# One vector-engine accumulator chain per head, later index lists, and reordered query and maximum work in a fused graph-attention and memory-layer kernel

### Which function is being tuned?

```python
x = x + graph_attention(layernorm(x), adj) # 4 heads of 32, mask adj (2048 x 2048), softmax over 2048, layernorm, gamma, beta
xn = layernorm(x)
q = (xn @ Wq).reshape(b, n, HEADS, DIM) * DIM ** (-0.5)
# product keys: 16 best of 128 in each of two halves, then the 16 best of their sums
scores, idx = jax.lax.top_k(sim, PK_TOPK)
final_scores, pk_idx = jax.lax.top_k(score, FINAL_TOPK)
final_indices = jnp.take_along_axis(index, pk_idx, axis=-1)
kv_scores = jax.nn.softmax(final_scores, axis=-1)
k = jnp.einsum('bnhk,bnhkd->bnhd', kv_scores, keys_table[ind])      # 16 gathered rows per token and head
v = jnp.einsum('bnhk,bnhkd->bnhd', kv_scores, values_table[ind])
sim = jnp.where(causal, jnp.einsum('bihd,bjhd->bhij', q, k), neg)
out = jnp.einsum('bhij,bjhd->bhid', jax.nn.softmax(sim), v)
x = x + out.transpose(0, 2, 1, 3).reshape(b, n, HEADS * DIM) @ Wo
```

### What was edited?

The two accumulators of two buffers each become one accumulator with four buffers. ACT no longer touches the sums: DVE opens a sum with row 0 (a multiply without an add), and adds rows 1 to 15 in one chain; the joining addition is gone. DVE also scales the 16 weights of a head, which ACT did. DVE's order within a step changes: the maximum of head h-2 stands between rows 0, 1 and 2; the choice of head h+2 ends at the end of the step; its indices are made only in step h+1, between rows 7 and 11, which is one step ahead of the gathers that need them (before: in step h, two ahead). The mask of the graph part is made one quarter in every step. The queries are computed two heads at a time in steps 0 to 3, and the similarities are moved to steps 0, 2, 5, 6.

```diff
@@ scalar engine
-            def weights(t, h):
-                act.wait_ge(idx_ready, nth(t, h))
-                nc.scalar.activation(wgt[:, w, :], wgt[:, w, :], ACT.Copy, scale=wrec[:, b:b + 1]).then_inc(w_ready, 1)
-            def start_sums(t, h):
-                act.wait_ge(w_ready, nth(t, h))
-                if not (isinstance(t, int) and t == 0 and h < 2):
-                    act.wait_ge(kv_ready, nth(t, h) + (BUFFERS - 2))
-                for k, to in ((0, acc[:, h % 2, :]), (1, acc_odd[:, h % 2, :])):
-                    act.wait_ge(row_in[k], nth(t, h) * 16)
-                    nc.scalar.activation(to, rows[:, k, :], ACT.Copy, scale=wgt[:, w, k:k + 1]).then_inc(started, 1)
@@ scalar engine, body
-                    if choose:
-                        weights(t, h + 2)
-                    if h == 0:
-                        for b in range(2):
-                            take_c(q_t[:, 4 * b:4 * b + 4, :].rearrange("p a b -> p (a b)"), p_c[:, :],
-                                   scale=float(D) ** -0.5)
+                    if h < MH // 2:
+                        take_c(q_t[:, 2 * h:2 * h + 2, :].rearrange("p a b -> p (a b)"), p_c[:, 0:2 * P],
+                               scale=float(D) ** -0.5)
...
-                    if h % 2 and (h < 4 or nxt):
-                        take_sim(t, (h + 3) // 2)
-                    if h < MH - 1 or nxt:
-                        start_sums(t, h + 1)
+                    if h in (0, 2) or nxt and h in (5, 6):
+                        take_sim(t, {0: 2, 2: 3, 5: 4, 6: 5}[h])
+                    if choose:
+                        choice_copies(t, h + 2)
@@ vector engine
+            def combine(t, h, k):
+                to = acc[:, h % SUMS, :]
+                dve.wait_ge(row_in[k], nth(t, h) * 16)
+                if k == 0:
+                    if not (isinstance(t, int) and t == 0 and h < SUMS):
+                        dve.wait_ge(kv_ready, nth(t, h) - (SUMS - BUFFERS))
+                    if weighed[0]:
+                        dve.wait_ge(dve_step, weighed[0])
+                    ins = nc.vector.tensor_scalar(to, rows[:, k, :], wgt[:, h, k:k + 1], None, ALU.mult)
+                else:
+                    dve.wait_ge(*done[0])
                     ins = nc.vector.scalar_tensor_tensor(to, rows[:, k, :], wgt[:, h, k:k + 1], to, ALU.mult, ALU.add)
...
-            def combine_end(t, h):
-                even = acc[:, h % 2, :]
-                dve.wait_ge(*done[1])
-                nc.vector.tensor_tensor(even, even, acc_odd[:, h % 2, :], ALU.add).then_inc(acc_ready, 1)
@@ index_end
                 nc.vector.tensor_scalar(idx[:, w, :], idx[:, w, :], float(w * NKEYS * NKEYS), None,
                                         ALU.add).then_inc(idx_ready, 1)
+                weighed[0] = mark(nc.vector.tensor_scalar(wgt[:, w, :], wgt[:, w, :], wrec[:, h % 2:h % 2 + 1], None,
+                                                          ALU.mult))
@@ vector engine, body
+                    combine(t, h, 0)
+                    if split_max:
+                        row_max_half(t, h - 2, chunks, 0)
+                    elif choose:
+                        choose_first(t, h + 2)
+                    combine(t, h, 1)
+                    if split_max:
+                        row_max(t, h - 2, chunks)
+                    elif choose:
+                        choose_place(h + 2, 0)
+                    combine(t, h, 2)
...
+                    combine(t, h, 7)
+                    if follow:
+                        index_match(t, h + 1)
+                    combine(t, h, 8)
+                    if follow:
+                        index_pick(t, h + 1)
+                    combine(t, h, 9)
+                    if follow:
+                        index_sum(t, h + 1)
+                    combine(t, h, 10)
+                    if follow:
+                        index_end(t, h + 1)
...
+                    combine(t, h, 15)
                     if choose:
                         choose_top(h + 2)
-                    combine(t, h, (9,))
-                    if choose:
                         choose_low(t, h + 2)
```

More of the change, by code:

```diff
@@ L91, in per_body @@
     sims = 2 + 2 * nxt
-    c = outs + stored + 2 + sims + nxt
+    c = outs + stored + MH // 2 + sims + nxt
     norms = int(0 < first < NT // 2) + (pieces > 0) + nxt
@@ L103 @@
 QUADS = 4
+SUMS = 4
 GROUPS = [(0, 3), (3, 6), (6, 9), (9, 12), (12, 15), (15, 16)]
@@ L138, in build @@
         bet = sb("bet", [P, D])
-        acc = sb("acc", [P, 2, 2 * D])
-        acc_odd = sb("acc_odd", [P, 2, 2 * D])
+        acc = sb("acc", [P, SUMS, 2 * D])
         o_t = sb("o_t", [P, P])
@@ L229, in build @@
         sim_ready, sim_free, top_ready, pos_ready = sem("sim_ready"), sem("sim_free"), sem("top_ready"), sem("pos_ready")
-        wsum_ready, w_ready, idx_ready, row_free = sem("wsum_ready"), sem("w_ready"), sem("idx_ready"), sem("row_free")
-        src_ready, started, zeroed = sem("src_ready"), sem("started"), sem("zeroed")
-        acc_ready, kv_ready, s_ready, max_ready = sem("acc_ready"), sem("kv_ready"), sem("s_ready"), sem("max_ready")
+        wsum_ready, idx_ready, row_free = sem("wsum_ready"), sem("idx_ready"), sem("row_free")
+        src_ready, zeroed = sem("src_ready"), sem("zeroed")
+        kv_ready, s_ready, max_ready = sem("kv_ready"), sem("s_ready"), sem("max_ready")
         aexp_ready, ot_ready, otc_ready = sem("aexp_ready"), sem("ot_ready"), sem("otc_ready")
@@ L293, in nth, with summed @@
             return t * (MH * parts) + (h * parts + k + 1)
+        def summed(t, h):
+            return nth(t, h, RING_PARTS, RING_PARTS - 1) + RING_PARTS
         def halves(chunks):
@@ L474, in choice_copies @@
                                      accum_out=wsum[:, b:b + 1]).then_inc(wsum_ready, 1)
-            def weights(t, h):
-                b, w = h % 2, h % MH
-                act.wait_ge(idx_ready, nth(t, h))
-                nc.scalar.activation(wgt[:, w, :], wgt[:, w, :], ACT.Copy, scale=wrec[:, b:b + 1]).then_inc(w_ready, 1)
             def attend_exp(t, h, chunks):
@@ L488, in attend_exp, with attend_copies @@
                                          accum_out=psum_row[:, b, i:i + 1]).then_inc(aexp_ready, 1 if chunks > 1 else 2)
-            def attend_copies(t, h, chunks, between=None):
+            def attend_copies(t, h, chunks):
                 for g in range(chunks):
                     take_x()
-                    if g == min(2, chunks) - 1 and between:
-                        between()
                 act.wait_ge(ot_ready, nth(t, h))
@@ L501, in store_kv @@
                 take_c(k_t[:, quad, h % MH, bass.ds((tile - 4 * quad) * P, P)], p_c[:, 0:P])
-                act.wait_ge(acc_ready, nth(t, h))
-                nc.scalar.activation(v[:, tile, h % MH, :], acc[:, h % 2, D:2 * D], ACT.Copy).then_inc(kv_ready, 1)
+                act.wait_ge(row_free, summed(t, h))
+                nc.scalar.activation(v[:, tile, h % MH, :], acc[:, h % SUMS, D:2 * D], ACT.Copy).then_inc(kv_ready, 1)
             def graph_src(g):
@@ L509, in graph_src @@
                                          scale=head_cols[j]).then_inc(src_ready, 1)
-            def start_sums(t, h):
-                w = h % MH
-                act.wait_ge(w_ready, nth(t, h))
-                if not (isinstance(t, int) and t == 0 and h < 2):
-                    act.wait_ge(kv_ready, nth(t, h) + (BUFFERS - 2))
-                for k, to in ((0, acc[:, h % 2, :]), (1, acc_odd[:, h % 2, :])):
-                    act.wait_ge(row_in[k], nth(t, h) * 16)
-                    nc.scalar.activation(to, rows[:, k, :], ACT.Copy, scale=wgt[:, w, k:k + 1]).then_inc(started, 1)
             def take_sim(t, c):
@@ L586, in _ @@
                 rsrc_copy(c)
-            weights(0, 0)
             act.wait_ge(rsrc_done, QUADS)
@@ L593, in _ @@
             choice_copies(0, 1)
-            weights(0, 1)
-            start_sums(0, 0)
             settle(T)
@@ L620, in body @@
                         store_kv(t, h - 1, chunks_of(first, h - 1) - 1)
-                    def between():
-                        if choose:
-                            choice_copies(t, h + 2)
-                    if norm_now or not (first or h > 1):
-                        between()
                     if first or h > 1:
-                        attend_copies(t, h - 2, chunks_of(first, h - 2), None if norm_now else between)
-                    if norm_now:
-                        sqrt_step()
+                        attend_copies(t, h - 2, chunks_of(first, h - 2))
                     if h < pieces:
@@ L635, in body @@
                         graph_relu(t, h + 1, (0, 1))
-                    if choose:
-                        weights(t, h + 2)
-                    if h == 0:
-                        for b in range(2):
-                            take_c(q_t[:, 4 * b:4 * b + 4, :].rearrange("p a b -> p (a b)"), p_c[:, :],
-                                   scale=float(D) ** -0.5)
```

(117 more changed lines are left out.)

### What did one profiled run look like?

The page is one execution under the profiler, slowest core; times in us unless marked ns, Lnnn a source line. Parts: engine busy times, 40 slices in busy tenths (PEclk is TensorE's granted clock), DMA queues, the critical chain, the costliest instruction groups (busy, mean ns, idle before and its releaser), DMA issues.

```text
span 2709.7 us, 38932 instructions
## 1 busy us (share of the span) xinstructions
PE 1950.8 (72%) x9094; PEld 1441.5 (53%) x9094; DVE 2162.3 (80%) x8152; ACT 1370.2 (51%) x3060; POOL 2004.7 (74%) x2056
## 2 busy tenths in 40 slices
PE   7677778778788887887655666666666776767766
PEld 5455556555566665665533444444444554555555
DVE  5888888878888888888777777787777777777774
ACT  5566566656566666666643333333334433434333
POOL 2777777777777777777777777777777777777774
PEclk8667777767777878878677777777778788788788
DMA  3334433433433433333333333333333333333332
GB/s 91 107 120 120 120 118 104 119 118 119 119 105 118 120 119 119 119 103 104 104 105 106 105 105 105 104 105 103 104 105 106 103 103 106 104 104 103 104 104 65
DMA packets 105737, 292.39 MB, mean 108 GB/s; under 512 B 33488, under 2 KB 37200, under 8 KB 103376
## 3 DMA queue, kind: packets, MB, share of 16 engines
q0 software_dynamic: 98304, 268.57, 34.4%
q1 hardware_dynamic: 6960, 21.59, 2.4%
q10 hardware_dynamic: 288, 0.28, 0.0%
HBM read 289.25 MB, written 1.05 MB: 107 GB/s over the span
## 4 chain that ended last, share of the span: by engine, by line
POOL 31%; issue 21%; PE 18%; DVE 14%; ACT 8%; DMA 7%; POOLq 0%; ACTq 0%; DVEq 0%; PEldq 0%
POOL rows L358 31%; DMA rows<-kv,idx 7%; PE p_o L874 6%; PE p_s L863 5%; DVE acc_odd L1160 3%; DVE acc L1160 2%; PE p_c L837 2%; DVE besti L1203 1%; ACT pt L442 1%; PE p_x L799 1%; DVE rest L1193 1%; DVE best L1198 1%; ACT L465 1%; DVE max_half L1285 1%; DVE besti L1192 1%
## 5 line engine op out<-in xcount | busy, mean ns | idle before, releaser
L358 POOL DMA_INDIRECT rows<-kv,idx x2048 | 1984.4, 969 | 652.2 <-issue 608.6
L874 PE MATMUL p_o<-pt,v 128*128 128x128 f32 x2560 | 527.5, 378 | 286.1 <-ACT pt L442 285.9
L874 PEld LDWEIGHTS p_o<-pt,v 128*128 128x128 f32 x2560 | 475.2, 281 | 336.9 <-ACT pt L442 336.9
L1160 DVE SCALAR_TENSOR_TENSOR acc<-rows,wgt,acc 128x256 f32<-128x256 f32 x896 | 429.0, 479 | 208.8 <-DMA rows<-kv,idx 101.0
L1160 DVE SCALAR_TENSOR_TENSOR acc_odd<-rows,wgt,acc_odd 128x256 f32<-128x256 f32 x896 | 426.9, 476 | 107.2 <-DMA rows<-kv,idx 100.9
L863 PE MATMUL p_s<-k_t,q_t 128*128 128x512 f32 x640 | 398.9, 764 | 29.2 <-PE p_o L874 18.2
L799 PE MATMUL p_x<-cst,prob 128*128 128x128 f32 x1280 | 255.3, 353 | 161.6 <-ACT prob L487 152.0
L442 ACT ACTIVATE pt<-p_x 128x512 f32<-128x512 f32 x560 | 316.1, 594 | 102.3 <-PE p_x L799 95.4
L837 PEld LDWEIGHTS p_c<-k_t,pt 128*128 128x128 f32 x1920 | 297.4, 237 | 48.5 <-ACT pt L442 40.7
L837 PE MATMUL p_c<-k_t,pt 128*128 128x32 f32 x1920 | 295.6, 309 | 24.7 <-ACT pt L442 24.5
L799 PEld LDWEIGHTS p_x<-cst,prob 128*128 128x128 f32 x1280 | 201.6, 184 | 182.0 <-issue 102.3
(11 more groups left out here) (180 smaller groups left out, 2699.6 us busy)
## 6 DMA issues: line engine op xcount, KB each, us to landing
rows<-kv,idx POOLq DMA_INDIRECT x2048, 2.8
v<-adj SPq DMA_DIRECT2D x16, 1024.0 KB
out<-x SPq DMA_DIRECT2D x16, 64.0 KB
x<-x SPq DMA_DIRECT2D x2, 384.0 KB, 4.9
rows<-wqpk SPq DMA_DIRECT2D x1, 512.0 KB, 10.3
rows<-keys SPq DMA_DIRECT2D x1, 512.0 KB, 12.5
wq_s<-wq SPq DMA_DIRECT2D x1, 512.0 KB, 12.3
wo_s<-wo SPq DMA_DIRECT2D x1, 512.0 KB, 13.4
```

Source lines behind the costliest of these rows:

```text
L358: nc.gpsimd.indirect_dma_start(out=rows[:, k, :], out_offset=None, in_=kv, in_offset=bass.IndirectOffsetOnAxis(ap=idx[:, h, k:k + 1], axis=0),
L874: blocks(prob, 4 * chunks, lambda m, block_t: nc.tensor.matmul(p_o[:, 0:P], v[:, m, h % MH, :], block_t, start=(m == 0), stop=(m == 4 * ch ...
L1160: ins = nc.vector.scalar_tensor_tensor(to, rows[:, k, :], wgt[:, h, k:k + 1], to, ALU.mult, ALU.add)
```

### How fast was the old version?

| what | value |
|---|---|
| time, median of 3 runs (lowest to highest) | 2714.59 us (2706.23 to 2717.08) |
| profiled execution: its time / its span | 2712.23 us / 2709.7 us |
| PE busy | 1950.8 us (72%) |
| DVE busy | 2162.3 us (80%) |
| ACT busy | 1370.2 us (51%) |
| POOL busy | 2004.7 us (74%) |
| granted PE clock, mean | 0.77 |
| HBM traffic over the span | 107 GB/s |

### Did it help?

Slower: a run takes 2.5% more time than it did.

The changed kernel takes 2784.82 us (median of 4 runs, 2774.4 to 2786.92) against 2714.14 us for the kernel before (4 runs, 2706.23 to 2717.08). The ratio is 1.025, with a 95% interval of 1.023 to 1.0271: 70.7 us slower. The kernel before was timed again beside the experiments: its median was 2711.1 us, and 2708.41 us in the session of the last two. Differences between sessions therefore carry an uncertainty of some 3 to 6 us.

The account below looks back on a forecast made before the run. The prediction took GpSimd's issue of the gathers as the bound: 2715 + 0 for VectorE's extra work, with 5 us allowed for pauses on the index list, gave 2720 us, between 2700 and 2765.

Parts of the forecast that it names:

- bound by GpSimd's issue of the gathers: GpSimd, 2048 gathers from 73.2 to 2680.1 us: one per 1.27 us with fixed 0.30 us gaps, no pause to fill.
- The extra work of VectorE: VectorE: some 0.5 us more per head, 60 us in all, against over 300 us of its waits; adds 0.
- some 4 us of slack: Index list behind row 10: ready about 16.5 us into a head, wanted at 20.3 us; pauses cost 5 us in all.
- The strongest way to the other side: VectorE reaches row 10 late by 5 us or more in 64 graph heads, GpSimd stands about 1 us each: 2780 us.

Follow-up runs that it names:

- the last two: Kernel before plus new sums, late root and head 6's opening choice in front: 2733.17 us; changed kernel with index list parts behind rows 0 to 3: 3251.14 us.

### Why was the prediction wrong?

- **The kernel before was bound by GpSimd's issue of the gathers, with no true pause.** Right. In the trace before, the 2048 gathers start 1.27 us apart on average, and no wait of GpSimd on VectorE is over 0.3 us. The Trainium skill (Perfetto Trace Analysis, "DMA Instruction — SWDGE (GPSIMD)") states that the profiler's end of such an instruction is that of the writing of descriptors, not that of the transfer. The trace agrees: the instructions take 0.95 us, and the rows land 2.8 us after issue.

- **The extra work of VectorE costs nothing.** Nearly right. It was put at about 60 us, and VectorE's busy time grew by 63.6 us. That close fit is in part luck: with the new sums alone, in the old order, it grew by 76.6 us. That kernel took 2721.94 us against 2711.1 us. With all the changed kernel's work, and only two waits on ScalarE moved, it took 2716.81 us.

- **The index list has some 4 us of slack, and pauses use it up for a loss of 5 us in all.** This is the term that failed, by its size: 5 us were allowed, and GpSimd's idle time in tiles 0 to 6 alone grew by 54.5 us. The mechanism was the right one: the list one head ahead, behind row 10, is what GpSimd then waited for (74.8 us put to it, longest 7.8 us). The slack was right too where there is no graph work: in tiles 8 to 15 of the changed kernel the list is ready 4.0 us (median) before GpSimd wants it, worked out from the timelines, as against 18.0 us before. In the tiles with graph work it is less even without the pauses: with the root and the similarities put right it is 3.6 us in the median, and 0.3 to 2 us in about every third head. What was mis-sized are the pauses. They were taken from the trace before: one of 3.13 us at a tile's end. The reordering itself made new ones. VectorE waited 50.8 us for ScalarE at the root of the graph norm (12 times, up to 6.6 us), 35.1 us at the similarities of the next tile (up to 6.1 us) and 23.3 us at the layernorm's root. In heads 4, 5 and 6 of tile 5 three of them follow each other, 14.1 us together, far over 4 us.

- **The strongest way to the other side, 2780 us.** This rival of the forecast had VectorE come late by 5 us in each of the 64 heads with graph work, and GpSimd stand about 1 us in each. It met the time, 2784.82 us, in part by luck. GpSimd stood 1.6 to 7.8 us on its index list in 12 of them, nearly all of them heads 6 and 7, and at most 2.0 us in the others; and 12.6 us of the loss in tiles 0 to 6 are no stands at all, but longer gathers. The range ended at 2765 us, below this rival, and should have held it: in the kernel before VectorE was already busy for 17.6 of the 20.5 us that a head takes in tiles 0 to 6.

**The main cause.** In the tiles with graph work ScalarE answers VectorE later than before at two places, and the index list, now only one head ahead, passes VectorE's delay on to GpSimd, which sets the time. Moving the square root of the graph norm back ahead of the 2 us exponential and the relus, two lines on ScalarE, brought the kernel from 2784.82 to 2733.15 us. Asking for the next tile's similarities behind row 4 of head 6 instead of row 0 brought it to 2716.81 us, 0.18% from the kernel before (0.06 to 0.29%). The root is 51.7 us, the similarities 16.3 us, and 5.7 us stay with the rest of the change against the 2711.1 us that the kernel before took beside these runs (2.7 us against the 2714.14 us of the first comparison). The two were only undone in this order, so their shares may overlap. With both undone GpSimd's idle time in tiles 0 to 6 is back at 273.9 us (272.6 before, 327.1 changed); its gathers there still take 882.8 us, against 874.4 us before.

**What the distance of the list does.** Pauses of like size at the same two places (55.0 and 33.0 us), in the old order with the list two heads ahead and the new sums, cost 11 to 14 us. Larger ones there (58.6 and 75.8 us) cost 63.5 us, by the ring of 16 rows. This points to the distance of the list as the other part of the cause, beside the pauses, but does not show it alone, since the rest of the order differs. A clean change of the distance was not made: with the list at the front of the step, the kernel took 3251.14 us, for another reason (658 us of waits for ScalarE's copies).

### What carries over to other kernels?

Where one engine runs without a pause and sets the time, look first at how early each of its inputs is ready. Then add up the pauses of the engine that makes them over several steps, since here three pauses in three steps added up to 14.1 us against a slack of 4 us. When work is moved on an engine with a fixed order, list every result that another engine waits for and see what now stands ahead of it: here a 0.29 us root behind 3.7 us of other work cost some 50 us. Take the pauses for the sum from what the new order will make, not from the trace before. A producer's list two steps ahead is the safer choice where memory allows it, though the runs here bear this out only in part.

### What did the runs show of the hardware that was not expected?

- The gathers are not all of one length. In tiles 0 to 6 of the kernel before, 117 of 896 took over 1.05 us where the median is 0.946 us; in the changed kernel it was 159 of 896, with a median of 0.949 us. Between 1390 and 2500 us it went the other way, 66 of 875 before and 34 of 879 after, and heads there take 20.2 us in place of 20.3 us. The Trainium skill (SBUF — State Buffer, "SBUF: two separate sides") states that GpSimd cannot write descriptors while VectorE runs an instruction in a mode that takes the port pair they share. The trace before has a pattern that fits: of the 56 gathers during which VectorE wrote a quarter of the graph's mask as bf16, 26 took over 1.05 us. No run here takes such a VectorE instruction away, so whether it is the reason stays open.
- The granted clock of TensorE in tiles 0 to 6 was 0.76 before, 0.72 in the changed kernel, 0.74 with the root put back and 0.76 with the similarities asked for later as well. So it is a mix of the levels of 1.2 and 2.4 GHz that moved with the order of work on ScalarE and VectorE alone. In the changed kernel TensorE was busy for 950.3 us of that stretch, in the last one for 914.0 us. Whether the lower clock made ScalarE's answers later still was not separated from the order.
- The first gather came at 73.2 us in some profiled runs and at 78.7 and 78.9 us in others, although the two kernels with only the root, or the root and the choice, put back are alike up to there (78.7 and 73.2 us). Some 5 us of a difference between single profiles are therefore no part of the change.
